# Experts of layer 1 with the first product made turned: weights copied to fixed slots, bias added in Gelu

## The edit

The first product of a tile is made turned: the weights are the stationary operand and the rows move, in four products of 128 columns, so that the hidden values come out with features on partitions. The weights of the tile's expert are copied by VectorE, with a register offset, into one of twelve fixed slots, up to ten tiles ahead; four bias values for each partition come with them. ScalarE adds the bias in four Gelu instructions, which write what the second product takes as its stationary operand. The turning of the hidden rows, its copy by ScalarE, the bias product and the bias parts in memory are gone. PSUM and the hidden values have four buffers each.

```diff
+W_SLOTS, W_AHEAD, H_RING = 12, 10, 4
+        b1T = sb("b1T", [P, E * C1], F32)
-        b1_parts = kept[:, 0:E * F1 // 2].bitcast(BF16)
+        w_slots = kept[:, 0:W_SLOTS * (F1 + C1)].rearrange("p (w n) -> p w n", w=W_SLOTS)
+        hidden1 = probs[:, :, :, :].rearrange("p a b c -> p (a b c)")[:, 0:H_RING * F1].rearrange("p (n w) -> p n w", n=H_RING)
...
 # sync: the split bias is no longer stored to and loaded from memory
-            sp.wait_ge(b1_zeroed, 1)
-            sp.dma_start(b1_parts[0:SPLIT, :], b1_dram).then_inc(b1_loaded, 16)
...
 # scalar, experts1_step
-                if 1 <= u <= TILES:
-                    v = u - 1
-                    act.wait_ge(h1_turned, b * TILES + v + 1)
-                    if v >= 2:
-                        act.wait_ge(y1_ready, b * TILES + v - 1)
-                    copy(hT[:, v % 2, :], psum[:, 3 + v % 2, :]).then_inc(hT_ready, 1)
                 if u < TILES:
-                    act.wait_ge(h1_ready, b * TILES + u + 1)
-                    if u >= 2:
-                        act.wait_ge(h1_turned, b * TILES + u - 1)
-                    act.activation(hg[:, u % 2, :], psum[:, 1 + u % 2, :], ACT.Gelu).then_inc(gelu_done, 1)
+                    i = b * TILES + u
+                    act.wait_ge(h1_ready, i + 1)
+                    if i >= H_RING:
+                        act.wait_ge(y1_ready, i - H_RING + 1)
+                    for c in range(C1):
+                        t = act.activation(hidden1[:, i % H_RING, c * P:(c + 1) * P], psum[:, 1 + i % H_RING, c * P:(c + 1) * P],
+                                           ACT.Gelu, bias=w_slots[:, i % W_SLOTS, F1 + c:F1 + c + 1])
+                    t.then_inc(gelu_done, 1)
...
 # tensor, experts1_step
-                    if u >= 2:
-                        pe.wait_ge(gelu_done, b * TILES + u - 1)
-                    e = experts[u]
-                    pe.matmul(psum[:, 1 + u % 2, :], xgT[:, k % 2, u % BT * P:(u % BT + 1) * P],
-                              f1_flat[:, bass.ds(e * F1, F1)], start=True, stop=False)
-
-                    pe.matmul(psum[:, 1 + u % 2, :], ones_bf[:, :], b1_parts[:, bass.ds(e * F1, F1)],
-                              start=False, stop=True).then_inc(h1_ready, 1)
+                    i = b * TILES + u
+                    pe.wait_ge(w_copied, i + 1)
+                    if i >= H_RING:
+                        pe.wait_ge(gelu_done, i - H_RING + 1)
+                    for c in range(C1):
+                        t = pe.matmul(psum[:, 1 + i % H_RING, c * P:(c + 1) * P], w_slots[:, i % W_SLOTS, c * P:(c + 1) * P],
+                                      xgT[:, k % 2, u % BT * P:(u % BT + 1) * P], start=True, stop=True)
+                    t.then_inc(h1_ready, 1)
                 if u % BT == 1 and k + 1 < GROUPS:
                     turn_rows1(b, k + 1)
-                if 1 <= u <= TILES:
-                    v = u - 1
-                    pe.wait_ge(gelu_done, b * TILES + v + 1)
-                    if v >= 2:
-                        pe.wait_ge(hT_ready, b * TILES + v - 1)
-                    for c in range(C1):
-                        t = pe.transpose(psum[:, 3 + v % 2, c * P:(c + 1) * P], hg[:, v % 2, c * P:(c + 1) * P], ident[:, :])
-                    t.then_inc(h1_turned, 1)
                 if u >= 2:
                     v = u - 2
-                    pe.wait_ge(hT_ready, b * TILES + v + 1)
+                    i = b * TILES + v
+                    pe.wait_ge(gelu_done, i + 1)
                     if v % BT == 0:
                         pe.wait_ge(y1_copied, b * GROUPS + v // BT)
                     e = experts[v]
                     for c in range(C1):
-                        t = pe.matmul(psum[:, 5, v % BT * D:(v % BT + 1) * D], hT[:, v % 2, c * P:(c + 1) * P],
+                        t = pe.matmul(psum[:, 5, v % BT * D:(v % BT + 1) * D], hidden1[:, i % H_RING, c * P:(c + 1) * P],
                                       f2_flat[:, bass.ds(e * F1 + c * P, D)], start=(c == 0), stop=(c == C1 - 1))
                     t.then_inc(y1_ready, 1)
...
 # vector
+            def copy_weights(first, end):
+
+                for i in range(first, min(end, B * TILES)):
+                    if i % PACK == 0:
+                        dve.wait_ge(tiles_ready[1], i // TILES + 1)
+                        word = dve.value_load(words[0:1, 1, i // PACK:i // PACK + 1], min_val=0, max_val=E ** PACK - 1)
+                        experts.extend([(word >> (E_BITS * k)) & (E - 1) for k in range(PACK)])
+                    if i >= W_SLOTS:
+                        dve.wait_ge(gelu_done, i - W_SLOTS + 1)
+                    e = experts[i]
+                    dve.tensor_copy(w_slots[:, i % W_SLOTS, 0:F1], f1_flat[:, bass.ds(e * F1, F1)])
+                    dve.tensor_copy(w_slots[:, i % W_SLOTS, F1:F1 + C1], b1T[:, bass.ds(e * C1, C1)]).then_inc(w_copied, 1)
+
             def layer1(b, first, last):
                 route = chain(route_link, WEIGH0_LINKS + (b + 1) * ROUTE_LINKS)
                 for u in range(TILES + 2):
+                    if u < TILES:
+                        i = b * TILES + u
+                        copy_weights(min(2 * i + 4, i + W_AHEAD), min(2 * i + 6, i + 1 + W_AHEAD))
                     experts1_step(b, u)
...
-                if u == U_BIAS:
-
-                    dve.wait_ge(fT_ready, F_GROUPS)
-                    dve.memset(kept[:, 0:E * F1 // 2], 0.0).then_inc(b1_zeroed, 1)
                 layer1_step(0, u, route)
+            dve.wait_ge(wT_copied, 3)
+            dve.wait_ge(fT_copied, F_GROUPS)
+            copy_weights(0, 4)
             layer1(0, True, False)
```

More of the change, by code:

```diff
@@ L240, in two_layers @@
         mp_st = sb("mp_st", [P, 8], F32)
-        b1_raw, b1_rest = (spare[0:NCH, i * P:(i + 1) * P] for i in range(2))
-        b1_split = spare[0:NCH, 2 * P:2 * P + SPLIT * P // 2].bitcast(BF16).rearrange("p (s n) -> p s n", s=SPLIT)
+        b1_raw = spare[0:NCH, 0:P]
         room = probs[:, :, :, :].rearrange("p a b c -> p (a b c)").rearrange("p (n g w) -> p n g w", n=6, g=2)
@@ L266, in two_layers @@
         outs_dram = [nc.dram_tensor(f"outs_dram{b}", [ROWS, D], F32, kind="Internal").ap() for b in range(B)]
-        b1_dram = nc.dram_tensor("b1_dram", [SPLIT, E * F1], BF16, kind="Internal").ap()
         zeros_dram = nc.dram_tensor("zeros_dram", [SPLIT, HH, S], BF16, kind="Internal").ap()
@@ L324, in two_layers @@
         rows1_loaded, y1_stored = ([sem(f"{n}{i}") for i in range(2)] for n in ("rows1_loaded", "y1_stored"))
[L325 to L328, removed]
+        xg1_turned, xgT1_ready, w_copied, h1_ready, gelu_done, y1_ready, y1_copied = (
+            sem("xg1_turned"), sem("xgT1_ready"), sem("w_copied"), sem("h1_ready"), sem("gelu_done"),
+            sem("y1_ready"), sem("y1_copied"))
         logits_saved, out_stored = sem("logits_saved"), sem("out_stored")
@@ L350, in two_layers @@
         U0 = 2 * (TURNS - BESIDE)
-        U_BIAS = U0 + F_GROUPS // 2
         LATE = 17
@@ L387, in _ @@
                     sp.dma_start(rows[:, i * third:(i + 1) * third], ring_f[:, 0:third]).then_inc(rows_zeroed, 16)
-            sp.wait_ge(biases_ready, 2)
-            sp.dma_start(b1_dram.rearrange("s (c n) -> c s n", n=P), b1_split).then_inc(scratch_stored, 16)
             def load_unit(b, g):
@@ L416, in _ @@
                 store_parts(b)
-            sp.wait_ge(scratch_stored, 32)
+            sp.wait_ge(scratch_stored, 16)
             sp.wait_ge(rows_zeroed, 16 * ZERO_DMAS * B)
@@ L752, in _ @@
             act.wait_ge(wT_ready, 2)
+            act.activation(b1T[:, :], psum[:, 1, 2 * E:2 * E + NCH], ACT.Copy)
             for dst, at in ((WgT, 0), (routerT, E)):
@@ L999, in _ @@
             pe.transpose(psum[:, 1, 0:E], wg_raw[:, :], ident[0:E, 0:E])
+            pe.transpose(psum[:, 1, 2 * E:2 * E + NCH], b1_raw, ident[0:NCH, 0:NCH])
             pe.transpose(psum[:, 1, E:2 * E], router_raw[:, :], ident[0:E, 0:E]).then_inc(wT_ready, 1)
@@ L1231, in layer1_step @@
                     product(cwT, b2_sb[:, :]).then_inc(b2_ready, 1)
-            f1_flat = f1T.rearrange("p c n -> p (c n)")
             f2_flat = f2T.rearrange("p c n -> p (c n)")
@@ L1370, in _ @@
             turn_rows1(0, 0)
-            pe.wait_ge(b1_loaded, 16)
             for b in range(0, B - 1):
@@ L1397, in small_work @@
                 dve.tensor_copy(iota_f[:, :], iota_i[:, :])
-                dve.tensor_copy(tile_row[:, :], tile_row_i[:, :])
+                dve.tensor_copy(tile_row[:, :], tile_row_i[:, :]).then_inc(biases_ready, 1)
                 dve.wait_ge(mats_loaded, 16 * 8)
                 link = chain(mp_link, 0)
[L1402 to L1405, removed]
                 flat = mp_raw[:, :, :].rearrange("p a b -> p (a b)")
@@ L1745, in experts1_step @@
                     dve.tensor_copy(y_sb[:, k % 2, :], psum[:, 5, :]).then_inc(y1_copied, 1)
+            f1_flat = f1T.rearrange("p c n -> p (c n)")
+            experts = []
+            def copy_weights(first, end):
```

(1 more changed line is left out.)

## The program it belongs to

```python
h1 = jnp.einsum('bth,efh->btef', x, w1) + b1          # E=8 experts, H=128 -> F=512
h1 = jax.nn.gelu(h1, approximate=False)
expert_outputs = jnp.einsum('btef,ehf->bteh', h1, w2) + b2
topk_expert_outputs = jnp.take_along_axis(expert_outputs, topk_indices[..., None], axis=2)
mixed_output = jnp.sum(topk_expert_outputs * topk_weights[..., None], axis=2)
```

## Baseline

| | |
|---|---|
| median of 3 runs | 1217.94 us (1217.4 to 1220.12) |
| profiled execution, its own time | 1222.48 us |
| its span in the trace | 1220.5 us |
| mean granted TensorE clock | 0.956 of full speed |
| busy: TensorE products, weight loads | 1124.2 us (92%), 538.9 us (44%) |
| busy: VectorE, ScalarE, GpSimd | 845.6 us (69%), 846.5 us (69%), 408.1 us (33%) |
| chain that ended last: TensorE, VectorE, ScalarE | 74%, 8%, 7% of the span |
| stretch 960 to 1040 us (one batch of experts of layer 1, nearly) | TensorE 76.00, VectorE 37.33, ScalarE 45.56, GpSimd 44.90 us busy |

### Its profile

One profiled execution on the slowest core, in us unless ns is written; L12 is line 12 of the kernel. 1 busy time (PEld: TensorE's weight loads), 2 busy tenths in 40 slices (PEclk: granted clock), 3 DMA queues, 4 the chain that ended last, 5 costly groups with the idle time before them and its releaser, 6 DMA issues.

```text
span 1220.5 us, 26730 instructions
## 1 busy us (share of the span) xinstructions
PE 1124.2 (92%) x9393; PEld 538.9 (44%) x9393; DVE 845.6 (69%) x1413; ACT 846.5 (69%) x1562; POOL 408.1 (33%) x880
## 2 busy tenths in 40 slices
PE   3789999999999999999999998998899999999993
PEld 1522222222222222222222226777677777776772
DVE  6878999999999999999999702456354443633022
ACT  2424999999999999999999983345556466465440
POOL 4431012522125221251312520503606537632404
PEclk9865999999999999999999999999899999999995
DMA  9431000100001000010001313533212223322212
GB/s 321 160 138 46 2 29 29 46 27 21 29 29 46 23 25 28 29 44 21 30 1 41 119 34 97 136 108 111 81 36 81 73 62 96 98 63 87 70 43 70
DMA packets 84856, 80.35 MB, mean 66 GB/s; under 512 B 10590, under 2 KB 70294, under 8 KB 84729
## 3 DMA queue, kind: packets, MB, share of 16 engines
q1 hardware_dynamic: 75004, 61.42, 16.7%
q0 software_dynamic: 8192, 16.79, 4.6%
q10 hardware_dynamic: 1536, 0.43, 0.2%
HBM read 42.53 MB, written 35.69 MB: 64 GB/s over the span
## 4 chain that ended last, share of the span: by engine, by line
PE 74%; DVE 8%; ACT 7%; issue 4%; POOL 3%; DMA 2%; SPq 1%; POOLq 0%; DVEq 0%; ACTq 0%
PE psum L1099 21%; PE psum L1128 20%; PE psum L1278 6%; PE psum L1256 6%; DVE mpart L1568 4%; PE psum L1269 3%; PE psum L1312 3%; PE psum L1053 3%; PE psum L1175 2%; POOL v_all L670 2%; ACT probs L830 2%; PE psum L1110 2%; PE psum L1330 2%; PE psum L1259 1%; ACT oT L803 1%
## 5 line engine op out<-in xcount | busy, mean ns | idle before, releaser
L1568 DVE TENSOR_REDUCE mpart<-psum 128x2 f32<-128x1024 f32 x512 | 590.7, 1217 | 20.0 <-PE psum L1053 18.8
L830 ACT ACTIVATE probs<-psum 128x512 f32<-128x512 f32 x1024 | 544.2, 598 | 28.6 <-PE psum L1128 15.5
L1053 PE MATMUL psum<-ring 51*128 51x512 bf16 x1024 | 329.7, 399 | 8.1 <-DVE mpart L1568 5.8
L1128 PE MATMUL psum<-ring 51*128 51x512 bf16 x1024 | 322.5, 386 | 1.8
L1099 PE MATMUL psum<-probs,v_all 128*9 128x256 f32 x4096 | 317.6, 383 | 5.2 <-ACT oT L803 1.6
L546 POOL TENSOR_TENSOR pool_pause<-ident 128x1 f32<-128x1 f32 x276 | 55.0, 199 | 495.0 <-DVE mx L1575 366.0
L850 ACT ACTIVATE probs<-psum 128x512 f32<-128x512 f32 x168 | 98.1, 595 | 131.4 <-PE psum L1269 81.5
L670 POOL DMA_INDIRECT v_all<-outs_dram,row_of x128 | 125.0, 976 | 150.9 <-DMA outs_dram<-probs 107.4
L1128 PEld LDWEIGHTS psum<-ring 51*128 51x128 bf16 x1024 | 71.1, 93 | 217.8 <-ACT probs L830 171.8
L1099 PEld LDWEIGHTS psum<-probs,v_all 128*9 128x9 f32 x4096 | 62.3, 89 | 207.2 <-issue 143.3
L657 POOL DMA_INDIRECT rows_dram<-xn_st,row_of x64 | 64.7, 1011 | 135.2 <-DVE row_of L1502 116.9
(11 more groups left out here) (232 smaller groups left out, 1082.7 us busy)
## 6 DMA issues: line engine op xcount, KB each, us to landing
probs<-rows_dram SPq DMA_DIRECT2D x48, 256.0 KB, 3.0
outs_dram<-probs SPq DMA_DIRECT2D x48, 256.0 KB, 2.4
rows_dram<-ring SPq DMA_DIRECT2D x12, 512.0 KB, 8.1
qk_parts_dram<-attn SPq DMA_DIRECT2D x8, 768.0 KB, 3.7
ring<-qk_parts_dram SPq DMA_DIRECT2D x64, 96.0 KB
ring<-qk_parts_dram SPq DMA_DIRECT2D x64, 64.0 KB
x_sb<-_attn_hidden_states_dram SPq DMA_DIRECT2D x4, 512.0 KB, 6.0
ring<-qk_parts_dram SPq DMA_DIRECT2D x64, 32.0 KB
```

The costliest lines, as they stand in the source:

```text
L830: act.activation(probs[:, step % PSLOTS, h, :], psum[:, s_bank("score", (b * Z + z) * NB + n), :], ACT.Exp).then_inc(exp_done, 1)
L1053: pe.matmul(psum[:, A_BANK + j % A_RING, :], ring[rows, g, 0, h % HH, q0:q0 + P], ring[rows, g, 1, h % HH, kh * BANK:(kh + 1) * BANK], sta ...
L1128: pe.matmul(psum[:, s_bank("score", (b * Z + z) * NB + n), :], ring[rows, g, 1, h % HH, s * P:(s + 1) * P], ring[rows, g, 0, h % HH, half ...
L1568: dve.tensor_reduce(mpart[:, y % 2, kh, h:h + A_READ, qt], psum[:, bank:bank + A_READ, :], AX.X, ALU.max).then_inc(amax_done, 1)
```

## A guess before measuring

TensorE was taken to set the pace in layer 1's experts; 15 us from the last batch plus 23 us from the other 72 tiles, less some 2 us for copies, gave 1218 - 36 = 1182 us, range 1160 to 1203.

## Timing with the edit

The kernel now needs 1.4% less time.

The changed kernel takes 1203.63 us (median of 4 runs, 1200.1 to 1204.41), the kernel before 1219.03 us (1217.4 to 1222.21): a ratio of 0.9863, 95% interval 0.9844 to 0.9882. The gain is 15.4 us, less than half of the 36 us forecast, and the time lies 0.6 us above the upper end of the forecast range, 1203 us. The profiled execution took 1203.63 us, its span is 1201.7 us, TensorE's mean granted clock 0.943 of full speed.

The account below looks back on a forecast made before the run.

Parts of the forecast that it names:

- TensorE's saving: Layer 1 experts: dropping bias product and turning cuts a tile from 2.41 to 1.78 us, at most 60 us over 96 tiles.
- ScalarE's load: Layer 1 experts: four 128x128 Gelus take 1.14 us a tile, about what one Gelu and one 512-column copy took.
- The last batch: Layer 1 experts without attention beside them: 24 tiles gain 0.63 us each, 15 us.
- the copies run ahead, so their latency is hidden: VectorE's weight copies run ahead of TensorE, hiding their latency, though they stand between links of the next batch's attention.
- 2 us for those inside chains: VectorE's copies inside attention's chains cost some 2 us that the lost bias load does not give back.
- its 2.5 us: VectorE's stretch from residual sum to end of normalisation, 14.3 us before, becomes about 2.5 us longer.
- of the other 72 tiles I count half: Three batches with attention beside the experts: half the 0.63 us saving a tile is counted, 23 us.
- The reason given for the half: Attention's VectorE chain takes 14.3 us while TensorE has five tiles, 12 us of old work, so little can be won.
- The way to slower: Register-offset copies cost some 1.5 us a tile, VectorE ends last in three batches, about 1224 us; chance of slower 0.06.
- 0.55 us estimated: VectorE's new work per tile: about 0.35 us for 512 columns, plus bias copy and register work, 0.55 us.

## Review

### Why the prediction was wrong in size, and right in direction

**The main cause.** The kernel became faster because TensorE lost the bias product and the turning of the hidden rows, and it became faster by only 15.4 us (1219.0 to 1203.6 us) because VectorE's new copies stood at the wrong places in VectorE's order and a single PSUM bank for results tied TensorE to that late order. With the same 96 copies moved to steps in which VectorE has little to do for the attention the kernel took 1186.2 us, 17.5 us less; with two banks for the results besides, 1168.9 us, another 17.3 us. With two banks and no copies at all (each tile then took the weights of expert number tile modulo 8) it took 1168.4 us, so the copies' work costs nothing that can be measured where VectorE has room for it.

**Right: TensorE's saving and ScalarE's load.** The forecast put a tile at 1.78 instead of 2.41 us and four Gelus at 1.14 us. The chain of the last batch shows two products of 0.89 us, ScalarE's timeline 1.14 us. The last batch, which has no attention beside it, was to gain 15 us and gained 14.2 us (64.69 to 50.50 us). That the two agree so closely is partly luck: with two banks for the results the same batch took 47.14 us, so its gain is one of 17.6 us less 3.4 us that the single bank cost.

**Wrong: "the copies run ahead, so their latency is hidden", with 2 us for those inside chains.** This term of the sum was mis-sized, and it is the main step that failed: their place cost 17.5 us (1203.6 us against 1186.2 us with the same copies in other steps, which is near the 1182 us forecast). That they run ahead of TensorE hides them from TensorE alone. VectorE works through its list in order, and what stands behind a copy is a link of the next batch's attention, for which TensorE will wait some steps later. The forecast named this order, but priced it in one stretch of a batch only, from the residual sum to the end of the normalisation, where it put 2.5 us and the trace shows 1.05 us (14.31 to 15.36 us); over three batches its 2.5 us would have been 7.5 us already, more than the 2 us in the sum. It left out the opening, where the copies go two a step until they are ten tiles ahead: six stand ahead of the first link and sixteen ahead of the first copy of results, and the opening, from the last residual sum of the first batch's attention to the first copy of results, grew from 20.84 to 26.84 us. With the copies in other steps it is 18.85 us. That VectorE takes its list strictly in order is also what the Trainium skill says, Perfetto Trace Analysis, section "Tensor Engine Instruction (MATMUL, LD_WEIGHTS)"; the trace agrees, as the first link starts at 880.00 us, after six copies; before the change it followed the residual sum at once, at 875.74 us.

**Missed: the bank for results.** The forecast had no term for it, because before the change the wait went the other way: VectorE waited for TensorE ahead of 21 of its 24 copies of results, and TensorE never waited for such a copy. A faster TensorE reversed the wait: in seven places, 22.9 us together, the second product of the next four tiles stood idle for VectorE's copy, which comes after whatever VectorE has to do for the attention. Around the normalisation that ended at 985.03 us such a wait was paid twice, since the products held up then stood ahead of the attention's next step on TensorE, the turning of the normalised rows: it started 2.6 us after its rows were ready (987.62 us). Part of what the bank cost stands in no such wait: in the last batch, where none is listed for VectorE's copy, it was 3.4 us. Two banks alone gave 9.2 us, with the copies moved to other steps 17.3 us: with the copies where they were TensorE then waited 14.7 us for the late normalisation instead, with the copies moved 4.8 us. The Trainium skill, Perfetto Trace Analysis, section "Matmuls", says that independent groups of products should rotate through PSUM banks so that the copy out of one overlaps the next; the run with two banks agrees, 1203.6 to 1194.4 us.

**Wrong: "of the other 72 tiles I count half", 23 us.** With the 2 us for copies it made 21 us for the three batches with attention. They gave 5.1 us, opening included (248.39 to 243.27 us). The reason given for the half was that attention's own chain leaves little to win there. But with the copies moved to other steps and two banks for the results the same stretches gave 37.2 us (248.39 to 211.19 us), most of the full 72 x 0.63 = 45 us. So the chain alone was not what held most of the gain back. With the copies moved and one bank these stretches gave 19.0 us (248.39 to 229.36 us), near the 23 us counted: that about half came out there is luck, since it was the bank and not the attention's chain that kept back most of the rest.

**The way to slower did not happen.** It wanted 1.5 us of copies a tile. The weight copy and the bias copy took 0.444 + 0.168 us on average, 0.61 us, against 0.55 us estimated. The estimate halved 0.69 us of a copy with 1,024 columns; most copies of 512 columns took 0.41 to 0.43 us, so part of the time does not shrink with the columns. The Trainium skill, VectorE: DVE Perf Modes, gives a fixed part of about 150 cycles at 0.96 GHz (section "The TRN2 errata") and two elements a cycle for a copy of this type (section "The perf-mode tier table"); an estimate by them is (150 + 256) / 0.96 = 423 ns, and the trace agrees, with a median of 427 ns.

**A suspect that cost nothing.** VectorE waited 20.6 us in front of its copies for a Gelu that frees a slot. Fifteen slots instead of twelve left the time at 1203.9 us.

### What to carry to other kernels

Work moved onto an engine that is not the bottleneck costs what it delays in that engine's order, not its busy time: look for the links of a chain behind it, and put it into steps where that engine waits anyway. When the engine that waited becomes faster, go through every buffer that it shares with a neighbour and ask who will wait then; a wait that reads "A for B" before can read "B for A" after, and one buffer more may be worth as much as the change. A wait with a large sum need not be a cause: 20.6 us of waits for slots were worth nothing, 22.9 us of waits for a bank were worth 9.2 us, and 12.2 us of the same waits, with the copies moved to other steps, were worth 17.3 us.

### What the runs showed of the hardware

Behind 4.45 us without a product, at 982.5 us of the changed kernel's trace, TensorE's granted clock was 0.50, and eight products with their weight loads that take 0.89 us at the full clock took 2.07, 1.71 and 1.45 us in the next three groups (chain of waits, from 982.56 us on), 2.6 us more than at the full clock, so this wait cost about 7 us and not 4.45 us. Not every wait did that: behind one of 3.50 us, which ended at 1019.6 us, the granted clock stayed at 1.00.
